# Attention 0 with one row group of TensorE per head, and the causal mask of prob set on GpSimd

**Profiler page.** The page is one execution under the profiler, slowest core; times in us unless marked ns, Lnnn a source line. Parts: engine busy times, 40 slices in busy tenths (PEclk is TensorE's granted clock), DMA queues, the critical chain, the costliest instruction groups (busy, mean ns, idle before and its releaser), DMA issues.

```text
span 1617.0 us, 25550 instructions
## 1 busy us (share of the span) xinstructions
PE 1465.1 (91%) x7612; PEld 1032.7 (64%) x7612; DVE 1140.1 (71%) x2429; ACT 965.1 (60%) x1647; POOL 374.1 (23%) x470
## 2 busy tenths in 40 slices
PE   4999996999999999999989999878988799878887
PEld 3787774555555555555557787666766588766666
DVE  6567776976766767677327778778787677867765
ACT  3678862166666666666768888644543355444454
POOL 7000003223132130310000002844443000034444
PEclk9999997999999999999989999989998799999999
DMA  6111100000000000000003111122221100022222
GB/s 190 37 40 53 40 27 1 1 1 2 1 3 1 1 3 1 1 1 1 1 28 125 47 52 40 66 79 78 104 80 59 39 13 19 28 79 80 104 79 79
DMA packets 23949, 68.08 MB, mean 42 GB/s; under 512 B 2592, under 2 KB 13088, under 8 KB 19552
## 3 DMA queue, kind: packets, MB, share of 16 engines
q1 hardware_dynamic: 23120, 66.67, 11.9%
q10 hardware_dynamic: 720, 0.04, 0.0%
HBM read 65.26 MB, written 1.44 MB: 41 GB/s over the span
## 4 chain that ended last, share of the span: by engine, by line
PE 68%; DVE 18%; ACT 6%; issue 6%; POOL 1%; DVEq 0%; DMA 0%; ACTq 0%; POOLq 0%
PE ps L457 12%; PE ps L458 11%; PE ps L459 11%; PE ps L1199 9%; PE ps L1177 9%; PE ps L1157 9%; DVE hs L936 3%; DVE mx L1307 2%; ACT hs_hi L880 2%; DVE xn L433 1%; PE ps L1574 1%; DVE hs_lo L912 1%; PE ps L1201 1%; PE ps L1179 1%; DVE nt L419 1%
## 5 line engine op out<-in xcount | busy, mean ns | idle before, releaser
L1307 DVE TENSOR_REDUCE mx<-ps 128x1 f32<-128x512 f32 (+3 forms) x640 | 352.5, 605 | 136.2 <-PE ps L1177 84.5
L1287 ACT ACTIVATE prob<-ps 128x512 f32<-128x512 f32 (+3 forms) x640 | 304.1, 535 | 152.4 <-PE ps L1199 75.4
L1177 PE MATMUL ps<-kT_m,qT_m 128*128 128x512 f32 (+3 forms) x640 | 231.2, 429 | 4.5 <-POOL qT_m L1365 1.9
L724 ACT ACTIVATE h<-ps,b1T 128x512 f32<-128x512 f32 x256 | 165.7, 682 | 74.6 <-PE ps L459 65.0
L735 DVE TENSOR_TENSOR h_lo<-h,h_hi 128x1024 fp32r<-128x1024 f32 x128 | 158.8, 1242 | 46.1 <-ACT h_hi L729 45.9
L1177 PEld LDWEIGHTS ps<-kT_m,qT_m 128*128 128x128 f32 x640 | 117.7, 197 | 111.6 <-DVE mx L1307 89.0
L912 DVE TENSOR_TENSOR hs_lo<-hs,hs_hi 128x512 fp32r<-128x512 f32 x136 | 121.3, 892 | 86.5 <-ACT hs_hi L880 85.5
L834 POOL TENSOR_TENSOR sgw<-sg,cwb1a 128x512 f32<-128x512 f32 x64 | 87.6, 1372 | 302.0 <-ACT sg L898 300.1
L1157 PE MATMUL ps<-prob,vq 128*32 128x512 f32 (+3 forms) x1280 | 149.9, 541 | 0.0
L880 ACT ACTIVATE hs_hi<-hs 128x512 fp32r<-128x512 f32 x136 | 85.7, 630 | 102.9 <-DVE hs L936 95.3
L729 ACT ACTIVATE h_hi<-h 128x1024 fp32r<-128x1024 f32 x128 | 135.8, 1061 | 6.3
(11 more groups left out here) (231 smaller groups left out, 2933.2 us busy)
## 6 DMA issues: line engine op xcount, KB each, us to landing
cwb<-cwd SPq DMA_DIRECT2D x32, 512.0 KB, 3.5
cwb1a<-cwd SPq DMA_DIRECT2D x16, 1024.0 KB, 4.7
cwb1b<-cwd SPq DMA_DIRECT2D x16, 1024.0 KB, 4.7
wraw<-in_W SPq DMA_DIRECT2D x16, 256.0 KB, 3.3
m1raw<-in_m SPq DMA_DIRECT2D x1, 3264.0 KB, 11.8
tabq<-in_rope SPq DMA_DIRECT2D x8, 256.0 KB, 3.1
tabk<-in_rope SPq DMA_DIRECT2D x4, 512.0 KB, 4.3
a0raw<-in_a0down SPq DMA_DIRECT2D x1, 1536.0 KB, 11.1
```

Source lines behind the costliest of these rows:

```text
L724: nc.scalar.activation(h[:, c, :], ps[:, c, :], ACT.Gelu, bias=b1T[:, e * CH + c:e * CH + c + 1]).then_inc(h_done, 1)
L1177: last = nc.tensor.matmul(o, qT_m[:, g % 2, hd, t * P:(t + 1) * P], kT_m[:, k0:k1], start=True, stop=not diag)
L1287: nc.scalar.activation(prob[:, (u % 2) * 4 + hd, jd * P:], ps[:, 4 + i % 3, jd * P:], ACT.Exp, scale=SCALE0).then_inc(exp0_done, 1)
L1307: nc.vector.tensor_reduce(out=mx0[:, g % 2, t, hd, c:c + 1], in_=ps[:, bank, 0:k1 - k0], axis=AX.X, op=ALU.max).then_inc(mx_done, 1)
```

**Old kernel.**

| what | value |
|---|---|
| time, median of 3 runs | 1618.7 us (1618.18 to 1625.79) |
| the profiled execution's own time, its span | 1618.77 us, 1617.0 us |
| busy in the span: TensorE, VectorE, ScalarE, GpSimd | 1465.1, 1140.1, 965.1, 374.1 us |
| L1177, matmuls of the max side, x640 | 231.2 us busy |
| L1199, matmuls of the prob side, x384 with qT_b | 127.4 us busy |
| L1157, value matmuls, x1280 | 149.9 us busy |
| L1307, row maxima on VectorE, x640 | 352.5 us busy, 136.2 us idle before |
| L1287, exp on ScalarE, x640 | 304.1 us busy, 152.4 us idle before |
| chain that ended last, share of the span: L1199, L1177, L1157 | 9%, 9%, 9% |
| the same: the mask matmuls L1201, L1179 | 1%, 1% |

**Computes.**

```python
q_c, q_e = einsum(x @ Wq_down, Wq_up_c), einsum(x @ Wq_down, Wq_up_e)   # k alike, v with Wv_up
q = concatenate([q_c, rope(q_e)]); k = concatenate([k_c, rope(k_e)])    # 16 heads, 2048 tokens, 8
scores = einsum('bhqd,bhkd->bhqk', q, k) / sqrt(8)
scores = where(causal, scores, -inf)
att = softmax(scores, axis=-1)
y = einsum('bhqk,bhkd->bhqd', att, v) @ Wc
```

**Patch.** Each head's matmuls take only that head's rows of the four-head tiles (24 on the max side, 32 on the prob side), of both operands; two heads are issued as a pair into two adjacent banks. The masked copies of the queries and their GpSimd steps are gone. One VectorE reduction takes the two banks of a pair (320 in place of 640). The max side keeps its mask matmuls. The prob side has none: after the exp of a unit that touches the diagonal, GpSimd sets the excluded entries of `prob` to zero for four heads by one `affine_select`, and the value matmuls of that unit wait for it. Banks are handed out in aligned pairs, and the loop over quads is cut 7 blocks later. `qn_a` and `qn_b` have two buffers each, and the constants for the head masks are gone. The core of the diff:

```diff
-            qT_m = sb("qT_m", [P, 2, 4, GW], F32R, s)
+            yeT = sb("yeT", [P, 2, 4, GW], F32R, s)
             vq = sb("vq", [P, TILES, 3 * 9 + 32], F32, s)
             oT = sb("oT", [P, GW], F32, s)
-            qn_b = sb("qn_b", [P, GW], F32R, s)
-            qT_b1 = sb("qT_b1", [P, 2, GW], F32R, s)
+            qn_b = sb("qn_b", [P, 2, GW], F32R, s)
+            qn_a1 = sb("qn_a1", [P, GW], F32R, s)
...
-                    add(start - 10, "TQ", g)
-                    add(start - 7 if g else base, "TK", g)
+                    add(start - 7 if g else base - 1, "TQ", g)
+                    add(start - 7 + 0.01 if g else base - 0.99, "TK", g)
                     done = before[g]
-                    add(start - 6, "MASK", "TQ", g, 0)
-                    add(start - 5, "MASK", "TQ", g, 1)
                     for t in range(GT):
                         width = g * GT + t + 1
-                        for hd in range(4):
-                            for c in range(g + 1):
-                                k0, k1 = width * c // (g + 1) * P, width * (c + 1) // (g + 1) * P
-                                add(m_at(done), "MX", g, t, hd, c, k0, k1, item)
+                        for c in range(g + 1):
+                            k0, k1 = width * c // (g + 1) * P, width * (c + 1) // (g + 1) * P
+                            for pair in range(2):
+                                add(m_at(done), "MX", g, t, pair, c, k0, k1, item)
...
-                    add(tb + 1.5, "MASK", "TB", g, 0)
-                    add(tb + 2.5, "MASK", "TB", g, 1)
 
                     for kt in range(4 * g + 4):
                         at = s_at(before[g] + 4 * min(kt, 4 * g) + sum((4, 3, 2, 1)[:max(kt - 4 * g, 0)]))
                         add(at, "S", g, kt, 0)
                         add(at + 0.48 * min(4, 4 * g + 4 - kt), "S", g, kt, 1)
+                        if kt >= 4 * g:
+                            add(at + 0.49 * min(4, 4 * g + 4 - kt), "CAUSAL", g, kt)
...
+            placed, last, cursor, quad = [], [None] * 4, 0, 0
+            of = lambda step: "T" if step[2] in ("TQ", "TK") else step[2]
             for step in steps:
-                if step[2] in ("TQ", "TK", "MX", "TB", "TO", "YT", "WC", "P1", "P2", "P3", "P4"):
-                    placed.append((step, len(users) % 4, users[-4] if len(users) > 3 else None))
-                    users.append(step)
+                if step[0] > quad * BLOCKS + ALIGN:
+                    cursor, quad = 0, quad + 1
+                if step[2] == "MX":
+                    cursor += cursor % 2
+                    bank = cursor % 4
+                    pair = [last[bank], last[bank + 1]]
+                    same = None not in pair and of(pair[0]) == of(pair[1])
+                    placed.append((step, bank, [max(pair, key=steps.index)] if same else pair))
+                    last[bank] = last[bank + 1] = step
...
         def a0_pe_values(pe, quad, g, kt):
 
             jd, u = a0_jd(g, kt), a0_unit(g, kt)
-            pe.wait_ge(exp0_done, SS * quad + 4 * u + 4 + CREDIT)
+            if kt >= 4 * g:
+                pe.wait_ge(causal_done, 16 * quad + kt + 1)
+            else:
+                pe.wait_ge(exp0_done, SS * quad + 4 * u + 4 + CREDIT)
...
+            if kind == "MX" and args[1] == args[2] == args[3] == 0:
+                wait_apart(pe, tqk_done, 8 * quad + 2 * args[0] + 2, pe_turn)
...
-                g, t, hd, c, k0, k1, item = args
-                if t == hd == c == 0:
-                    pe.wait_ge(qm_done, 8 * quad + 2 * g + 2)
-                    pe.wait_ge(tqk_done, 8 * quad + 2 * g + 2)
-                o = ps[:, bank, 0:k1 - k0]
+                g, t, pair, c, k0, k1, item = args
+                pe.sem_inc(pe_turn, 1)
+                w = k1 - k0
                 diag = k1 == (g * GT + t + 1) * P
-                last = nc.tensor.matmul(o, qT_m[:, g % 2, hd, t * P:(t + 1) * P], kT_m[:, k0:k1], start=True, stop=not diag)
+                for i in range(2):
+                    rows = slice(32 * (2 * pair + i), 32 * (2 * pair + i) + QUAD_K)
+                    last = nc.tensor.matmul(ps[:, bank + i, 0:w], qn_a[g % 2][rows, t * P:(t + 1) * P], kT_m[rows, k0:k1], start=True, stop=not diag)
                 if diag:
-                    last = nc.tensor.matmul(o[:, k1 - k0 - P:], cmaskT[:], identb[:], start=False, stop=True)
+                    for i in range(2):
+                        last = nc.tensor.matmul(ps[:, bank + i, w - P:w], cmaskT[:], identb[:], start=False, stop=True)
                 last.then_inc(mx_ps, 1)
...
-                    pe.wait_ge(bm_done, 8 * quad + 2 * g + 2)
+                    pe.wait_ge(tb_done, 4 * quad + g + 1)
                 if kt == 4 * g and half == 0:
                     pe.wait_ge(kts_done, 4 * quad + g + 1)
-                for hd in (2 * half, 2 * half + 1):
-                    i = 4 * u + hd
-                    keys, queries = kT_s[:, kt * P:(kt + 1) * P], qT_b[g % 2][hd]
-                    pe.wait_ge(exp0_done, SS * quad + (i - 2 if i > 2 else 0) + CREDIT)
-                    diag = kt >= 4 * g
-                    last = nc.tensor.matmul(ps[:, 4 + i % 3, jd * P:], keys, queries[:, jd * P:], start=True, stop=not diag)
-                    if diag:
-                        last = nc.tensor.matmul(ps[:, 4 + i % 3, jd * P:(jd + 1) * P], identb[:], cmaskT[:], start=False, stop=True)
-                    last.then_inc(s0_ps, 1)
+                i0 = 4 * u + 2 * half
+                wait_apart(pe, exp0_done, SS * quad + (i0 - 1 if i0 > 1 else 0) + CREDIT, pe_turn)
+                for i, hd in ((i0, 2 * half), (i0 + 1, 2 * half + 1)):
+                    rows = slice(32 * hd, 32 * hd + HR)
+                    nc.tensor.matmul(ps[:, 4 + i % 3, jd * P:], kT_s[rows, kt * P:(kt + 1) * P], qn_b[rows, g % 2, jd * P:], start=True, stop=True).then_inc(s0_ps, 1)
...
-                g, t, hd, c, k0, k1, item = args
+                g, t, pair, c, k0, k1, item = args
                 dve.wait_ge(mx_ps, MXS * quad + item + 1)
-                nc.vector.tensor_reduce(out=mx0[:, g % 2, t, hd, c:c + 1], in_=ps[:, bank, 0:k1 - k0], axis=AX.X, op=ALU.max).then_inc(mx_done, 1)
+                nc.vector.tensor_reduce(out=mx0[:, g % 2, t, 2 * pair:2 * pair + 2, c:c + 1], in_=ps[:, bank:bank + 2, 0:k1 - k0], axis=AX.X, op=ALU.max).then_inc(mx_done, 1)
             elif kind == "MC":
...
-            elif kind == "MASK":
-                of, g, pair = args
-                loaded, moved, src = (tqk_done, qm_done, qn_a[:]) if of == "TQ" else (tb_done, bm_done, qn_b[:])
-                if not pair:
-                    wait_apart(pool, loaded, 8 * quad + 2 * g + 1 if of == "TQ" else 4 * quad + g + 1, pool_turn)
-                for hd in (2 * pair, 2 * pair + 1):
-                    o = qT_m[:, g % 2, hd, :] if of == "TQ" else qT_b[g % 2][hd]
-                    mask = headmask[:, 0 if of == "TQ" else 1, hd:hd + 1]
-                    last = nc.gpsimd.tensor_scalar(o, src, mask, 0.0, ALU.mult, ALU.add)
-                    last.then_inc(mask_step if hd % 2 == 0 else moved, 1)
+            elif kind == "CAUSAL":
+                g, kt = args
+                jd, u = a0_jd(g, kt), a0_unit(g, kt)
+                wait_apart(pool, exp0_done, SS * quad + 4 * u + 4 + CREDIT, pool_turn)
+                diagonal = prob[:, (u % 2) * 4:(u % 2) * 4 + 4, jd * P:(jd + 1) * P]
+                nc.gpsimd.affine_select(out=diagonal, in_=diagonal, compare_op=ALU.is_ge, fill=0.0, base=0,
+                                        pattern=[[0, 4], [1, P]], channel_multiplier=-1).then_inc(causal_done, 1)
```

More of the change, by code:

```diff
@@ L89, in program @@
             lgT = sb("lgT", [P, GW], F32, s)
-        with ExitStack() as s:
-            qT_b2 = sb("qT_b2", [P, 2, GW], F32R, s)
         sb("region_yl", [P, 2 * GW])
@@ L100, in program @@
         with ExitStack() as s:
-            qn_a = sb("qn_a", [P, GW], F32R, s)
+            qn_a0 = sb("qn_a0", [P, GW], F32R, s)
         sb("region_cwpad", [P, GW])
@@ L129, in program @@
         one = sb("one", [P, 1])
-        headmask = sb("headmask", [P, 2, 4])
         A_SIZE, B_SIZE, C_SIZE = 16384, 15360, 8448
@@ L198, in program @@
         sb("region_b", [P, B_SIZE])
-        qT_b = [[xT_lo[:, hd * GW:(hd + 1) * GW] for hd in range(4)], [qT_b1[:, 0, :], qT_b1[:, 1, :], qT_b2[:, 0, :], qT_b2[:, 1, :]]]
+        qn_a = (qn_a0, qn_a1)
         with ExitStack() as s:
@@ L270, in program @@
         y1t_ps = sem("y1t_ps")
-        mask_step = sem("mask_step")
-        qm_done = sem("qm_done")
-        bm_done = sem("bm_done")
+        pe_turn = sem("pe_turn")
+        causal_done = sem("causal_done")
         raw_done = sem("raw_done")
@@ L1030, in program @@
         LAG = 76
+        ALIGN, CUT = LAG - 0.5, LAG + 7
         def a0_steps():
@@ L1045, in a0_steps @@
                     tb = end + 4
-                    build = max(tb - 2 * BLOCKS, base - 56 + 4 * g) if g < 3 else base + 12
```

(74 more changed lines are left out.)

**Estimate beforehand.** It took TensorE's in-order queue to set attention 0's pace, 3.2 us a unit falling to 2.7: 73 us gained, plus 12 for dropped masks and shorter start, less 20 for the select, 65 us; hence 1554 us, range 1515 to 1592.

**Effect.** Run time went up by 13.9%.

The changed kernel is slower: 1844.26 us (median of 4 runs, 1839.28 to 1861.25) beside 1620.99 us before (1618.18 to 1625.79), a ratio of 1.139 with a 95% interval of 1.131 to 1.148. The profiled execution after took 1839.28 us, its span is 1837.5 us.

A forecast was written before the change was run, and what follows sets the result against it.

The forecast's parts named there:

- I put a pair at 0.28 us instead of 0.47: Attention 0 score matmuls on TensorE: two heads on different rows overlap, each pair taking 0.28 us instead of 0.47.
- the forecast gain: Attention 0, TensorE: four overlapping pairs a unit save about 0.75 us, leaving TensorE some 2.4 us of work.
- the weight loads: Attention 0, TensorE: weight loads of 194 ns each may not overlap fully when two heads stream side by side.
- With three engines level they will not all stay full: Attention 0: TensorE, VectorE and ScalarE each need 2.4 us, value matmuls block the queue 1.0 us; 2.7 us a unit expected.
- its 460 us: Attention 0, about 340 to 800 us: the stretch expected to shrink by 16%, or 73 us.
- shorter start: Together with the dropped prob masks (1% of the chain), it was to add about 12 us of gain.
- The reduction of two banks at about 1.2 us: Attention 0, VectorE: two reductions of about 1.2 us a unit, each two of 685 ns less one fixed part.
- The select: GpSimd, 64 times: about 693 ns each plus hand-over, partly hidden but exposed in narrow diagonal units; some 20 us lost.
- The rival named as strongest: Weights load serially, queue waits behind 64 selects (0.7 us each) and banks: about 30 us lost, 1650 us; slower given 0.06.

**Why the prediction was wrong.**

The prediction was 1554 us, faster; the measured time is 1844 us, 14% slower than before.

**The main cause, which the prediction did not have at all: TensorE's clock.** It took every step's cost at the clock of the kernel before. In attention 0 the granted clock was at or near 1.00 (2.4 GHz) before and 0.50 (1.2 GHz) after, because the score matmuls address 24 or 32 of the array's rows instead of 128. The runs show it by steps. With all score matmuls of the changed kernel on 128 rows, in the same order, pairs and waits, the clock was 0.91 to 1.00 from 340 us on and the kernel took 1673.2 us. With 64 rows, so that a pair covers all 128, the clock was 0.84 to 1.00 from 380 to 800 us and the kernel took 1643.7 us. These two mix the scores of several heads, so exp had its scale times 0.001 in them; with that scale and the narrow rows the clock was 0.50 from 340 to 980 us, and the kernel took 1837.2 us. So going from 64 rows to 24 or 32 costs 1837.2 - 1643.7 = 193.5 us. Zeros in one operand did not lower the clock: the masked copies of the kernel before were zero outside one head's rows, and with them it was 1.00. All of TensorE's work in the stretch pays, not the narrow matmuls alone: the value matmuls, which were not changed, went from 1.00 to 1.87 us a unit.

Waits for other engines are not what held it low: TensorE was busy for 54.92 of 60 us after, and with an extra matmul of 128 rows ahead of each pair of the max side it was busy for 60.00 of 60 us (680 to 740 us) at a clock of 0.50. The busy share of the page says that an instruction is in flight, not how much of the array works. The Trainium skill, page "TensorE: Matmul & The Clock Gate", section "What's actually happening", puts the clock down to how busy the engine has recently been. The two levels that it names agree with the 0.50 and 1.00 of the windows; being busy in the profile's sense was not enough here, as the 60.00 of 60 us show, and there the measurement decides.

The rows do not explain all of the low clock. From 300 to 340 us, where in the new order the max side runs almost alone, the clock was 0.92 before, 0.54 after, and 0.70 with 128 rows in the new order, so there the order has a part in it.

**"I put a pair at 0.28 us instead of 0.47": the overlap was right, but not what a pair costs between other shapes.** Two matmuls on different rows do start together and run side by side. With 64 rows at full clock a pair of 512 columns stepped in 0.23 or 0.34 us where a pair of the same shape came next. Where another shape came next, as the value matmuls do behind every second prob pair, it stepped in 0.43 us, and in the changed kernel's stretches at 2.4 GHz in 0.42 to 0.43. Against 0.47 us that is a fifth to a quarter of the forecast gain. The prediction doubted the weight loads; what it left out was the change of shape. The Trainium skill, page "TensorEngine Tiling (Array Packing)", section "Key Properties", states that a change of tiling mode drains TensorE. The trace agrees, with 0.43 us ahead of another shape beside 0.23 to 0.34 ahead of the same.

**"With three engines level they will not all stay full": the right direction, too small a size.** The prediction allowed 2.7 us a unit where each engine had 2.4 us of work, which over its 460 us is some 43 us. With full rows in the new order the kernel took 1673.2 us, and the kernel before with the select alone took 1607.5: 65.7 us for issuing two heads at a time, waiting for two banks, reducing two banks at once and the changed order. Part of that is clock (0.91 to 1.00 from 340 to 800 us beside 0.97 to 1.00 with the select alone, and the 0.70 before it). From 340 to 780 us 19.6% of the chain is VectorE's reductions, issue and exp; with the select alone these three had 4.5%. How the 65.7 us split among the parts was not tried. The "shorter start" did not come: the first value matmul started at 325.5 us before and at 339.9 us after (338.6 with full rows).

**The reduction of two banks at about 1.2 us: right.** The 128x1024 form took 1.22 us, two of 128x512 took 1.37. But from 340 to 780 us VectorE was not what limited the kernel before: the reductions had under 1% of the chain, and in the new order they have 3.8% in the changed kernel and 7.8% with full rows. Only from 270 to 340 us did they lead before, with 57% of the chain, beside 45% after. What the reduction of two banks gained there was not tried alone.

**The select: near in duration, wrong in sign.** It was put at 693 ns and at 20 us of loss in sum, against some 12 us won by dropping the masks and a shorter start. It took 634 ns and was nearly hidden (some 3 us of the chain from 340 to 780 us), and the exchange alone made the kernel before 16.6 us faster (ratio 0.989, interval 0.986 to 0.992). With it undone in the changed kernel, that one took 1870.2 us instead of 1844.3.

**The rival named as strongest (pairs do not overlap, the queue stands behind the selects, 1650 us)** had one part of the truth, that pairs gain little here, but for another reason, and TensorE did not stand behind the selects. That its 1650 us lie near the time with 64 rows (1643.7 us) is chance. It lacked the clock too.

The account, from medians: the select -16.6 us, the new order +65.7, overlap -29.5 (128 to 64 rows), narrow rows +193.5. That is +213.1 us; measured +223.3. Of the 10 us between them, 3 lie in the kernel before, which read 1624.06 us beside the runs with 128 and 64 rows and 1620.99 beside the changed kernel, and 7 lie between the changed kernel and the one with the scale of exp changed alone (1844.3 less 1837.2), which is within the spread of their runs. The four runs behind 1837.2 us spread from 1822.2 to 1859.38 us, so the 193.5 is good to some 20 us.

**What to carry to other kernels.**

Packing small matmuls into row groups can cost clock for everything around them: here score matmuls on 24 or 32 rows did, though four of them ran side by side in places, and pairs of 64 rows mostly did not. Look at the granted clock first when matmuls that were not touched grow longer. Price a packed pair by what follows it (0.43 us ahead of another shape, 0.23 to 0.34 ahead of the same, against 0.47 for two in a row of full matmuls), not by its streams alone; an order that keeps pairs of one shape together should keep more of the gain, which no run here tried. Two changes that travel together are worth timing apart: of this one, the select on its own was 1.1% faster.

**What the runs showed of the hardware that was not expected.**

- The granted clock was 0.50 for nearly all of 340 to 980 us with score matmuls of 24 and 32 rows, and 0.84 to 1.00 from 380 to 800 us with 64 rows, though TensorE was busy for less of the time there (51.41 against 54.92 us from 620 to 680 us, at clocks of 1.00 and 0.50).
- Ahead of matmuls of the same shape a pair of 64 rows and 512 columns stepped in 0.23 or 0.34 us, ahead of another shape in 0.43 us. Four matmuls on four groups of rows, two of 24 and two of 32, started within 0.01 us of each other and took 0.79 us together at 1.2 GHz.
- One filler of 128 rows by 512 columns ahead of each pair of the max side did not hold the clock up: it moved between 0.98 (380 to 440 us) and 0.50 (680 to 740 us), and four executions spread from 1887.74 to 1975.43 us.
- A GpSimd `affine_select` over 128x512 f32 took 634 ns, and set behind exp it delayed TensorE's matmuls by 0.5 us and their weight loads by 1.9 us in 440 us.
